# A decoder layer's expert stage: the third step from the end adds into the even sum, and the odd sum is loaded two steps sooner

## The chip, the cores and the metric

The kernel runs on one core of one Trainium2 chip. The metric is device time in microseconds (us). Three runs of the kernel before were timed; their median is 560.97 us.

## The reference

One decoder layer over 2 x 1024 tokens of width 256: self-attention, cross-attention on a context of 64 rows, and a mixture of 16 experts of which every token takes 4; after each part the residual is added and a layer norm taken. What matters here is the last part:

```python
def body(acc, expert):
    w1e, b1e, w2e, b2e, ce = expert
    hmid = jax.nn.gelu(x @ w1e + b1e, approximate=False)
    return (acc + (hmid @ w2e + b2e) * ce[:, None], None)
out, _ = jax.lax.scan(body, jnp.zeros_like(x), (w1, b1, w2, b2, c.T))
...
x = _layernorm(x + _L0_ffn_ref(x, ...))
```

The kernel doesn't compute every expert for every token: it sends each token to its four experts and adds the weighted results up again, token by token.

## The kernel before, in words

**Steps.** After routing, the tokens of each expert lie in a DRAM table in groups of 256 rows. One step t takes one group through its expert: SyncE (SP) loads the rows and the expert's two weight matrices, TensorE (PE) turns the rows and runs two matmul chains, each product as three passes over split operands, ScalarE (ACT) and VectorE (DVE) split operands and apply the gelu, and ACT scales the result into `yb` (`y_out`, L1460). How many steps there are is known only at run time: `more` pairs beyond PAIRS_LEAST = 16. The trace shows 78 scatters (76 of L715, 2 of L734), two for each step but the last, hence 40 steps, t = 0 to 39, and `more` = 4.

**Two sums.** The results go back through GpSimd (POOL). For each step it turns the token numbers into integers (`home_rows`, the CAST of L699) and issues two scatters, c = 0 and c = 1, each of 128 rows of 256 floats, which add their rows in DRAM (`results`, L715; the second step from the end is `results_halved`, L734). Even steps add into `sums[0]`, which starts as the residual, odd steps into `sums[1]`, which starts as zeros. `st_y[p][c]` counts the landings of sum p, 16 for each scatter. Before its scatters a step waits until the step before it on the same sum has landed, since two scatters in flight could add to one row. As even and odd steps take turns, that wait is for a scatter two steps back. The last step (39) isn't scattered: PE adds it straight into PSUM through one-hot matrices (`chosen`, L1952 on DVE; `add_chosen`, L1227 on PE).

**Order.** Every engine runs its stages in the order that `pipeline_upto` writes out: a prologue, a loop on the hardware, and three closing steps, in which `closing` can put another function in place of a stage, by how many steps it stands from the end. The key (results, 2) is step 38 and (results, 1) is step 39; (results, 3) would be step 37. All of a POOL function's waits stand in POOL's one queue.

**The end.** SP waits for all odd scatters (L533: 19 landings of each c, the last of them step 37's), loads `sums[1]` into `total2` with 4 DMAs of 512 KB (L535), waits for all even scatters (L537: 20 landings, the last of them step 38's), loads `sums[0]` into `total` with 8 DMAs of 256 KB (L530), and then stores the output tiles (L542). DVE adds `total2` into PSUM (L1971) behind `add_chosen`; PE adds `total` on top (`add_even`, L1233); then come DVE's layer norm statistics (L1975, L1980), POOL's power (L747), and ACT's scaling (L1537). Two other waits read the counters that the change touches or delays: ACT's `y_out_halved` (step 38) waits for the landing of step 36 before it overwrites `yb[0]`, and DVE's `home_further` (step 39, L1913) waits for the CAST of step 37.

Of the kernel before, what the change touches and what calls it, by code (L numbers as in the profile page):

```python
# [36 lines left out]
PAIRS_LEAST = LEAST // 2  # L37
# [18 lines left out]
def done(t):  # L56

    return t + 1 + BIAS
# [63 lines left out]
def pipeline_upto(eng, more, stages, closing={}, begin=EARLY_STEPS):  # L122


    depth = max(skew for skew, _ in stages)
    first = EARLY_STEPS + depth + depth % 2 + 2

    for t in range(first):
        for skew, fn in stages:
            if t - skew >= begin:  # L130
                fn(t - skew, (t - skew) % 2, (t - skew) // 2)
    with eng.Fori(first // 2, PAIRS_MOST) as i:
        with eng.If(i < more + PAIRS_LEAST):
            for q in range(2):
                for skew, fn in stages:
                    par = (q - skew) % 2
                    fn(i * 2 + (q - skew), par, i + (q - skew - par) // 2)
    for q in range(depth):
        for skew, fn in stages:
            if q < skew:  # L140
                par = (q - skew) % 2
                closing.get((fn, skew - q), fn)(more * 2 + (2 * PAIRS_LEAST + q - skew), par, more + (PAIRS_LEAST + (q - skew - par) // 2))


def decoder_layer(nc, x, ctx, mask, qkv_w, qkv_b, out_w, out_b, wq, wk, wv, wo,
# [3 lines left out]
    sums = [nc.dram_tensor(f"expert_sum{p}", [TOKENS + SLOT, D], F32, kind="Internal").ap() for p in range(2)]  # L149
# [5 lines left out]
    with ExitStack() as stack:  # L155
        names = []

        def sem(name):
            return stack.enter_context(nc.semaphore(name))
# [129 lines left out]
        def sbl(name, shape, dt=F32):  # L289
            return sb(name, shape, dt, late)  # L290
# [25 lines left out]
        home_row = sbl("home_row", [P, 2, 2], U32)  # L316
# [8 lines left out]
        yb = sbl("yb", [P, 2, 2, D])  # L325
# [26 lines left out]
        passed = sem("passed")  # L352
# [29 lines left out]
        st_y = [[sem(f"st_y{p}{c}") for c in range(2)] for p in range(2)]  # L382
# [34 lines left out]
        def _(sp):  # L417
# [107 lines left out]
            more = sp.value_load(more_pairs[0:1, 0:1], min_val=0, max_val=PAIRS_MOST - PAIRS_LEAST)  # L525
# [4 lines left out]
                sp.dma_start(total[:, 2 * m:2 * m + 2], sums[0][m * 2 * P:(m + 1) * 2 * P, :].rearrange("(a p) d -> p a d", p=P)).then_inc(pair_in[m], 16)  # L530

            for c in range(2):
                sp.wait_ge(st_y[1][c], more * 16 + 16 * (PAIRS_LEAST - 1))  # L533
            for m in range(NT // 4):
                sp.dma_start(total2[:, 4 * m:4 * m + 4], sums[1][m * 4 * P:(m + 1) * 4 * P, :].rearrange("(a p) d -> p a d", p=P)).then_inc(odd_in[m], 16)  # L535
            for c in range(2):
                sp.wait_ge(st_y[0][c], more * 16 + 16 * PAIRS_LEAST)  # L537
            for m in range(NT // 2):
                load_even(m)
            for m in range(NT // 2):  # L540
# [6 lines left out]
        def _(pool):  # L547
# [140 lines left out]
            closing = [(4, dispatch_first), (3, root2), (4, dispatch_rest)]  # L688
# [7 lines left out]
            def home_rows(t, p, k):  # L696
                pool.wait_ge(hmon, done(t))
                pool.sem_inc(passed, 1)
                pool.tensor_copy(home_row[:, p], home_on[:, p, :, E]).then_inc(hmrow, 1)  # L699
# [19 lines left out]
            def no_results(t, p, k):  # L719
                pass  # L720

            def results_halved(t, p, k):

                for c in range(2):
                    pool.wait_ge(st_y[p][c], 16 * k)
                home_rows(t, p, k)
                pool.wait_ge(hmrow, done(t))
                for c in range(2):
                    if c == 0:
                        pool.wait_ge(yok_part, 1)  # L730
                    else:
                        pool.wait_ge(yok, done(t))
                    pool.sem_inc(passed, 1)
                    pool.indirect_dma_start(  # L734
                        out=sums[p], out_offset=bass.IndirectOffsetOnAxis(ap=home_row[:, p, c:c + 1], axis=0),
                        in_=yb[:, p, c], in_offset=None, compute_op=ALU.add).then_inc(st_y[p][c], 16)

            pool.wait_ge(tb, 1)
            more = pool.value_load(more_pairs[0:1, 0:1], min_val=0, max_val=PAIRS_MOST - PAIRS_LEAST)
            pipeline_upto(pool, more, [(3, results)], closing={(results, 2): results_halved, (results, 1): no_results}, begin=0)  # L740


            for m in range(NT // 2):
# [1267 lines left out]
```

## Time and profile before

| What | us |
|---|---|
| three timed runs | 562.51, 560.94, 560.97 |
| median | 560.97 |
| span of the profiled execution, first to last instruction | 569.5 |
| PE busy in it | 537.2 (94%) |
| POOL busy in it | 307.2 (54%) |
| last scatter (step 38, c = 1) issued, landed | 541.49, 549.54 |

The span is that of one profiled execution. No time from outside is recorded for that execution; the span alone is 8.5 us above the median of the timed runs, so an absolute time isn't read off it, only differences are carried over to the median. Starts are counted in us from the first instruction.

### The profile page before, as it was taken

What the parts mean: (1) busy time and instruction counts of PE and PEld (TensorE: products, weight loads), DVE (VectorE), ACT (ScalarE), POOL (GpSimd) and SP (SyncE); (2) the same over time, 40 slices, a digit from 0 to 9 for tenths busy, and PEclk for the clock granted to TensorE, in tenths of its full rate; (3) what the DMA queues carried; (4) which work ended last, traced back from release to release, by engine and by line L of the source; (5) the groups of instructions that cost most, each with busy time, mean ns of one, the idle gap of its engine ahead of it and who ended that gap; (6) DMA issues with size and microseconds to landing.
All of it is one profiled execution on the core that took longest, in us unless ns stands there. A gap on an engine that the chain in (4) does not pass through costs nothing.

```text
span 569.5 us, 14216 instructions
## 1 busy us (share of the span) xinstructions
PE 537.2 (94%) x4048; PEld 498.0 (87%) x4048; DVE 392.7 (69%) x833; ACT 324.1 (57%) x658; POOL 307.2 (54%) x322
## 2 busy tenths in 40 slices
PE   6999999999998999989889999999999999999983
PEld 4988988898887987878777899999999999999861
DVE  2645655556567777778453698888888888878675
ACT  2424334334344655545365687877887877887605
POOL 6650111001112666665657468887888887787713
PEclk9999999999999999999999999999999999999998
DMA  8799999990000232323869999999999999999486
GB/s 264 250 384 386 384 387 386 385 361 1 1 1 1 84 122 84 103 79 119 297 196 255 272 256 274 261 253 264 268 260 259 264 256 263 271 257 243 46 247 211
DMA packets 91558, 127.49 MB, mean 224 GB/s; under 512 B 6708, under 2 KB 62708, under 8 KB 91528
## 3 DMA queue, kind: packets, MB, share of 16 engines
q1 hardware_dynamic: 76328, 107.23, 57.9%
q0 software_dynamic: 14304, 19.67, 16.9%
q10 hardware_dynamic: 896, 0.23, 0.2%
q8 instruction: 14, 0.23, 0.2%
q14 instruction: 16, 0.13, 0.1%
HBM read 62.59 MB, written 64.52 MB: 223 GB/s over the span
## 4 chain that ended last, share of the span: by engine, by line
PE 82%; DVE 6%; DMA 3%; issue 2%; another core or an unknown queue 2%; ACT 2%; POOL 1%; SPq 0%; ACTq 0%; POOLq 0%; DVEq 0%
PE ps L394 19%; PE ps L395 18%; PE ps L396 18%; PE ps L909 3%; PE ps L1171 3%; PE ps L1104 2%; PE ps L982 2%; PE ps L1090 2%; PE ps L945 2%; PE ps L966 2%; PE ps L974 1%; DMA expert_sum<-yb,home_row 1%; PE ps L1033 1%; PE ps L1026 1%
## 5 line engine op out<-in xcount | busy, mean ns | idle before, releaser
L715 POOL DMA_INDIRECT expert_sum<-yb,home_row x76 | 154.8, 2036 | 50.9 <-POOL home_row L699 23.1
L394 PE MATMUL ps<-gT_h,w_h 128*128 128x256 f32 x288 | 83.6, 290 | 1.3 <-issue 1.3
L394 PE MATMUL ps<-w_h,h_h 128*128 128x256 f32 x288 | 81.0, 281 | 0.7 <-DVE h_l L1923 0.7
L395 PE MATMUL ps<-w_l,h_h 128*128 128x256 f32 x288 | 81.5, 283 | 0.0
L396 PE MATMUL ps<-w_h,h_l 128*128 128x256 f32 x288 | 81.4, 283 | 0.0
L396 PE MATMUL ps<-gT_h,w_l 128*128 128x256 f32 x288 | 80.6, 280 | 0.0
L395 PE MATMUL ps<-gT_l,w_h 128*128 128x256 f32 x288 | 80.5, 279 | 0.0
L654 POOL DMA_INDIRECT expert_rows<-x_all,idx x64 | 63.8, 997 | 27.1 <-issue 20.7
L1494 ACT ACTIVATE hf<-ps,b1s 128x256 f32<-128x256 f32 x140 | 54.9, 475 | 28.1 <-PE ps L396 27.2
L1923 DVE TENSOR_TENSOR h_l<-hf,h_h 128x1024 fp32r<-128x1024 f32 x35 | 42.9, 1226 | 31.9 <-ACT h_h L1501 31.8
L634 POOL TENSOR_SCALAR ve<-mv 128x1 f32<-128x1 f32 x16 | 3.5, 218 | 111.4 <-DVE mv L1660 111.4
L394 PEld LDWEIGHTS ps<-gT_h,w_h 128*128 128x128 f32 x288 | 54.3, 188 | 1.5 <-issue 1.5
L394 PEld LDWEIGHTS ps<-w_h,h_h 128*128 128x128 f32 x288 | 54.6, 189 | 0.9 <-DVE h_l L1923 0.9
L395 PEld LDWEIGHTS ps<-gT_l,w_h 128*128 128x128 f32 x288 | 54.3, 188 | 0.0
L396 PEld LDWEIGHTS ps<-gT_h,w_l 128*128 128x128 f32 x288 | 54.1, 188 | 0.0
L395 PEld LDWEIGHTS ps<-w_l,h_h 128*128 128x128 f32 x288 | 54.1, 188 | 0.0
L396 PEld LDWEIGHTS ps<-w_h,h_l 128*128 128x128 f32 x288 | 54.0, 188 | 0.0
L699 POOL CAST home_row<-home_on 128x2 uint32<-128x2 f32 x35 | 44.9, 1283 | 4.2 <-DVE home_on L1913 4.2
L1897 DVE TENSOR_TENSOR w_l<-w1f,w_h 128x1024 fp32r<-128x1024 f32 x36 | 44.1, 1226 | 1.2
L1902 DVE TENSOR_TENSOR w_l<-w2f,w_h 128x1024 fp32r<-128x1024 f32 x36 | 43.8, 1217 | 1.2 <-ACT w_h L1485 1.2
L1485 ACT ACTIVATE w_h<-w2f 128x1024 fp32r<-128x1024 f32 x36 | 38.4, 1067 | 0.7 <-DMA w2f<-in_L_ffn_w 0.7
L1501 ACT ACTIVATE h_h<-hf 128x1024 fp32r<-128x1024 f32 x35 | 37.1, 1060 | 1.1
(300 smaller groups left out, 1425.6 us busy)
## 6 DMA issues: line engine op xcount, KB each, us to landing
expert_rows<-zeros SPq DMA_DIRECT2D x32, 1152.0 KB, 14.4
w1f<-in_L_ffn_w SPq DMA_DIRECT2D x40, 512.0 KB
w2f<-in_L_ffn_w SPq DMA_DIRECT2D x40, 512.0 KB
xg<-expert_rows SPq DMA_DIRECT2D x40, 288.0 KB
expert_sum<-zeros SPq DMA_DIRECT2D x10, 256.0 KB, 9.8
x_all<-in_x SPq DMA_DIRECT2D x8, 256.0 KB, 7.4
expert_sum<-x_all SPq DMA_DIRECT2D x8, 256.0 KB
total<-expert_sum SPq DMA_DIRECT2D x4, 512.0 KB, 7.3
```

Of the source, the lines that this page charges most:

```text
L394: pe.matmul(o, ah, bh, start=first, stop=False)
L395: pe.matmul(o, ah, bl, start=False, stop=False)
L396: return pe.matmul(o, al, bh, start=False, stop=last)
L654: pool.indirect_dma_start(out=xg_dram, out_offset=bass.IndirectOffsetOnAxis(ap=idx[:, t, r:r + 1], axis=0), in_=x_all[:, p * TPB + tile_of ...
L699: pool.tensor_copy(home_row[:, p], home_on[:, p, :, E]).then_inc(hmrow, 1)
L715: pool.indirect_dma_start(out=sums[p], out_offset=bass.IndirectOffsetOnAxis(ap=home_row1[:, t, c:c + 1] if early else home_row[:, p, c:c + ...
L1485: act.activation(w2_h[:, p], w2f[:, p], ACT.Copy).then_inc(w2h, 1)
L1494: ins = act.activation(hf[:, p, j], ps[:, 2 + 2 * p + j // 2, (j % 2) * SLOT:(j % 2 + 1) * SLOT], ACT.Gelu, bias=b1s[:, j, ds(t, 1)])
L1501: act.activation(h_h[:, p], hf[:, p], ACT.Copy).then_inc(hh, 1)
L1897: dve.tensor_tensor(w1_l[:, p], w1f[:, p], f(w1_h[:, p]), ALU.subtract).then_inc(w1l, 1)
L1902: dve.tensor_tensor(w2_l[:, p], w2f[:, p], f(w2_h[:, p]), ALU.subtract).then_inc(w2l, 1)
L1923: dve.tensor_tensor(h_l[:, p], hf[:, p], f(h_h[:, p]), ALU.subtract).then_inc(hl, 1)
```

## The change

Step 37 gets a function of its own. Its scatters go to `sums[0]`, and before its CAST it waits until the even step before it (36) has landed. Step 38 now waits for one landing more of `sums[0]`, that of step 37. `sums[1]` is complete when step 35 has landed, and SP loads it from then on; the load of `sums[0]` waits for 21 landings instead of 20.

```diff
             for c in range(2):
-                sp.wait_ge(st_y[1][c], more * 16 + 16 * (PAIRS_LEAST - 1))
+                sp.wait_ge(st_y[1][c], more * 16 + 16 * (PAIRS_LEAST - 2))
             for m in range(NT // 4):
                 sp.dma_start(total2[:, 4 * m:4 * m + 4], ...).then_inc(odd_in[m], 16)
             for c in range(2):
-                sp.wait_ge(st_y[0][c], more * 16 + 16 * PAIRS_LEAST)
+                sp.wait_ge(st_y[0][c], more * 16 + 16 * (PAIRS_LEAST + 1))
...
+            def results_crossed(t, p, k):
+                for c in range(2):
+                    pool.wait_ge(st_y[0][c], 16 * k + 16)
+                home_rows(t, p, k)
+                pool.wait_ge(hmrow, done(t))
+                pool.wait_ge(yok, done(t))
+                pool.sem_inc(passed, 1)
+                for c in range(2):
+                    pool.indirect_dma_start(
+                        out=sums[0], out_offset=bass.IndirectOffsetOnAxis(ap=home_row[:, p, c:c + 1], axis=0),
+                        in_=yb[:, p, c], in_offset=None, compute_op=ALU.add).then_inc(st_y[0][c], 16)
+
             def results_halved(t, p, k):
                 for c in range(2):
-                    pool.wait_ge(st_y[p][c], 16 * k)
+                    pool.wait_ge(st_y[0][c], 16 * k + 16)
                 home_rows(t, p, k)
...
-            pipeline_upto(pool, more, [(3, results)], closing={(results, 2): results_halved, (results, 1): no_results}, begin=0)
+            pipeline_upto(pool, more, [(3, results)], closing={(results, 3): results_crossed, (results, 2): results_halved, (results, 1): no_results}, begin=0)
```

## Rows read from the trace of the kernel before

**Rows 1.** The page: its span, and the chain by engine.
```profile
span 569.5 us, 14216 instructions
...
PE 82%; DVE 6%; DMA 3%; issue 2%; another core or an unknown queue 2%; ACT 2%; POOL 1%; SPq 0%; ACTq 0%; POOLq 0%; DVEq 0%
```

**Rows 2.** The chain that ended last, its end: start us, us, what.
```profile
541.49 8.05 DMA expert_sum<-yb,home_row
...
549.61 0.37 SPq L530
```

**Rows 3.** The timeline of SP: start us, us, queue, line, operation.
```profile
539.58 3.50 SPq L535 DMA_DIRECT2D total<-expert_sum  x4
```

**Rows 4.** The timeline of POOL, steps 35 to 38, and step 4's cast and first scatter.
```profile
522.41 1.81 POOL L715 DMA_INDIRECT expert_sum<-yb,home_row  x1 [0.30 <-DMA expert_sum<-yb,home_row]
...
525.79 2.45 POOL L715 DMA_INDIRECT expert_sum<-yb,home_row  x1 [0.81 <-POOL home_row L699]
528.55 1.81 POOL L715 DMA_INDIRECT expert_sum<-yb,home_row  x1 [0.30 <-issue]
529.79 1.31 POOL L699 CAST home_row<-home_on 128x2 uint32<-128x2 f32 x1
533.91 1.55 POOL L715 DMA_INDIRECT expert_sum<-yb,home_row  x1 [2.80 <-ACT yb L1460]
535.77 1.54 POOL L715 DMA_INDIRECT expert_sum<-yb,home_row  x1 [0.30 <-issue]
...
538.87 2.32 POOL L734 DMA_INDIRECT expert_sum<-yb,home_row  x1 [0.84 <-ACT yb L1471]
541.49 1.54 POOL L734 DMA_INDIRECT expert_sum<-yb,home_row  x1 [0.30 <-issue]
...
326.54 0.19 POOL L699 CAST home_row<-home_on 128x2 uint32<-128x2 f32 x1 [4.16 <-DVE home_on L1913]
```

**Rows 5.** Both scatters of step 37 by their line: us from issue to landing.
```profile
DMA to landing us min/median/max: 3.8/3.8/3.8
```

**Rows 6.** Three stretches: start:end, length, busy by engine, PEclk, DMA share, GB/s.
```profile
527.30:527.80 0.50, 0.50 (x6) 0.50 (x5) 0.50 (x2) 0.50 (x2) 0.50 (x1) 1.00 0.02 2
530.50:532.50 2.00, 1.34 (x11) 1.34 (x12) 0.58 (x1) 0.23 (x1) 0.61 (x1) 1.00 0.60 66
532.50:535.90 3.40, 3.40 (x31) 3.40 (x31) 1.41 (x2) 3.04 (x7) 1.68 (x2) 1.00 0.00 0
```

**Rows 7.** The timeline of DVE from step 36's scatters on, and beside step 4's cast.
```profile
525.59 1.23 DVE L1897 TENSOR_TENSOR w_l<-w1f,w_h 128x1024 fp32r<-128x1024 f32 x1
...
529.86 1.23 DVE L1923 TENSOR_TENSOR h_l<-hf,h_h 128x1024 fp32r<-128x1024 f32 x1 [0.92 <-ACT h_h L1501]
...
534.18 1.23 DVE L1902 TENSOR_TENSOR w_l<-w2f,w_h 128x1024 fp32r<-128x1024 f32 x1 [0.91 <-ACT w_h L1485]
535.99 0.69 DVE L1930 TENSOR_TENSOR h_l<-hf,h_h 128x512 fp32r<-128x512 f32 x1 [0.59 <-ACT h_h L1515]
537.31 0.69 DVE L1930 TENSOR_TENSOR h_l<-hf,h_h 128x512 fp32r<-128x512 f32 x1 [0.63 <-ACT h_h L1515]
...
538.54 2.36 DVE L1952 TENSOR_TENSOR chosen<-column,away 128x1024 fp32r<-128x1024 f32 x2
...
542.40 2.35 DVE L1952 TENSOR_TENSOR chosen<-column,away 128x1024 fp32r<-128x1024 f32 x2
...
326.48 0.69 DVE L1918 TENSOR_TENSOR gT_l<-ps,gT_h 128x512 fp32r<-128x512 f32 x1
```

**Rows 8.** The timeline in the tail: PE's last chosen matmul, DVE's last odd adds and statistics.
```profile
551.24 0.28 PE L1227 MATMUL ps<-y_l,chosen 128*128 128x256 f32 x1
...
550.76 1.50 DVE L1971 TENSOR_TENSOR ps<-ps,total 128x512 f32<-128x512 f32 x2 [0.40 <-DMA total<-expert_sum]
...
560.98 0.76 DVE L1975 BATCH_NORM_STATS2 tbn<-ps 128x6 f32<-128x256 f32 x2
...
562.13 0.76 DVE L1975 BATCH_NORM_STATS2 tbn<-ps 128x6 f32<-128x256 f32 x2
```

## The prediction, made blind

> **What bounds the kernel now.** I read the page first. PE carries 82% of the chain that ended last [rows 1]; the change touches no instruction ahead of step 37's scatters, so that part keeps its time. Then the chain's end: PE hands over to the last scatter, step 38's c = 1. It is issued at 541.49 and lands 8.05 us later, at 549.54; SP starts loading the even sum at 549.61, 0.07 us after, and the tail hangs on that load [rows 2]. So the time hangs on one moment, the last scatter's landing; call it X = 549.54. From X to the end of the span are 20.0 us. Third, why 8.05 us: step 37's scatters took 3.8 us each from issue to landing [rows 5], with the DMA engines idle in the 3.4 us before [rows 6]. With a duration of 1.54 us [rows 4], that is 2.2 us after the instruction's end; step 38's c = 1 needed 8.05 - 1.54 = 6.5. What differs is SP's load of the odd sum, 4 x 512 KB issued from 539.58 on [rows 3]. That collision costs 4.3 us on the path, and the change moves it.
>
> **What is removed.** The odd load starts once step 35 has landed. Its c = 1 was issued at 522.41 [rows 4]; the engines are idle at 527.3 to 527.8 [rows 6]. I take 527.8, so the load moves from 539.6 to 527.8. With the scatter beside it, it took about 10 us (539.58 to 549.54); from 527.8 that ends at 537.8, before step 38 scatters. Alone this gives 4.3 us. SP has nothing else queued behind these waits, and the weights are all loaded.
>
> **What is added.** POOL's turns break up. Today step 37 waits for 35, two steps back. Now 37 waits for 36, and 38 for 37, and each wait stands ahead of the CAST, so one turn is: landing, wake, cast, scatter, scatter, landing. Nothing is queued on POOL behind but step 38 and the tail's powers. The prices:
>
> - wake: 0.1 us, from SP's 0.07 [rows 2].
> - cast: 0.19 us when POOL and DVE leave it alone (at 326.54), 1.31 at 529.79 [rows 4]. That one ended at 531.10, DVE's h_l at 531.09 [rows 7]. I read this as DVE's two-input operations on SBUF holding POOL up until they end; a DVE operation that reads PSUM (326.48) ran beside the cast of 0.19 without holding it [rows 4, 7].
> - cast to first scatter: 0.82; between scatters: 0.30 [rows 4].
> - scatter: 1.54 us. It also waits for the port at its start alone: the one at 525.79 ended at 528.24, 1.42 after DVE's w_l ended at 526.82, while the one at 533.91 ran 1.55 straight through the w_l that began at 534.18 [rows 4, 7]. So a scatter that starts inside such an operation ends 1.42 after it.
> - end of c = 1 to landing: 2.2 us on idle engines.
>
> **The unknown** is when step 36 lands, since the odd load now falls on it: c = 1 is issued at 528.55 and ends at 530.36 [rows 4]. Bounds: 2.2 us after, as for step 37 with no load (the 0.60 share at 530.5 to 532.5 followed by nothing says it lands at 532.6 today [rows 6]), and 6.5, as for step 38. Step 38's c = 1 ended 3.45 us after SP's first load; step 36's ends 530.36 - 527.8 = 2.5 after. Nearer the loaded row, in proportion: 2.2 + 4.3 x 2.5 / 3.45 = 5.3. So L = 535.7.
>
> **The sum**, against DVE's operations as they stand today [rows 7]. Wake 535.8, cast to 536.0 (h_l begins at 535.99). First scatter at 536.8, DVE free until 537.31: ends 538.35. Second at 538.65, inside the first of two `chosen` operations (538.54, 2.36 for both, so a boundary at 539.7): ends 539.7 + 1.42 = 541.1. Lands 543.3. Wake 543.4, inside the third `chosen`, which ends at 543.6: cast done 543.65. First scatter at 544.5, inside the fourth, which ends at 544.75: ends 546.2. Second at 546.5, beside additions into PSUM, which don't hold it: ends 548.0. X = 550.2, **0.7 us later**. The 4.3 us won is spent by two turns of 7.5 us each in series. Other waits: ACT's for step 36 was reached at about 537, after 535.7, so it costs nothing (from L = 537 on it would, with over 1 us of slack behind it); DVE's for step 37's cast was passed at 537.9, after 536.0. The tail is taken as unchanged, 20.0 us: DVE's odd adds end at 552.26, and without waits for DMA they still end near 552.2, since PE's last `chosen` matmul ends at 551.52 and an add of 0.7 follows it [rows 8]. That gives 560.97 + 0.7 = **561.7 us**. The span of 569.5 is 8.5 above the median, so only the difference is carried over; 0.3% of the median, about what a measurement of this kernel can tell from no change, is 1.7 us.
>
> **A rule against the trace.** The row says that step 38's c = 1 took 6.5 us to land beside the load, as if it stood behind it. Fair turns would give less: the scatter keeps the engines busy for 0.60 x 2.0 = 1.2 us [rows 6], so one load packet for each of its own at most doubles that: 2.2 + 1.2 = 3.4, and L = 533.8. The Trainium skill, page "DMA: Bandwidth & Descriptors", section "Queues, rings and completion order", has each DMA engine go round between the queues that have work, a packet at a time. By that rule the sum would be rival 1's; the 6.5 us speak against it.
>
> **Rivals.**
>
> 1. *Fair turns*, L = 533.8. Cast done by 534.1; first scatter 534.9, held to 535.4, ends 536.8; second 537.1, ends 538.65, lands 540.85; cast 541.1 between the `chosen` pairs; first scatter 542.0 to 543.5, second 543.8, held to 544.75, ends 546.2. X = 548.4: -1.1, **559.9**. For it: the load starts slowly and step 36 is ahead of part of it. Still within 0.3%. 0.20.
> 2. *No collision at all*, L = 532.6. Step 37 scatters as today [rows 4], lands 539.5; cast 539.8 at the boundary, scatters end 542.3 and 545.0, X = 547.2. The tail can't follow by 2.3 us: DVE's odd adds still end at 552.26, its statistics start at 552.3 at the earliest, and at 1.15 us a pair (560.98 to 562.13) the eighth starts at 552.3 + 7 x 1.15 = 560.35 instead of 562.13 [rows 8]. Gain 1.8, **559.2**. Against it: 2 MB right beside the scatter. 0.10.
> 3. *Slower: the cast costs 1.3 us in either turn*, as at 529.79, though POOL wakes from idle and DVE is between operations [rows 4, 7]. From L = 535.7: cast to 537.1, scatters 537.9 (held to 538.0) to 539.45 and 539.75, held to 540.9, to 542.3; lands 544.5; cast to 545.9; scatters 546.7 to 548.3 and 548.6 to 550.1; X = 552.3: +2.8, **563.8**. It decides once step 37's c = 1 misses 539.7. 0.17.
> 4. *Step 36 lands last of all*, L = 537.8, with the load's last rows, as step 38 does today. Step 37 then scatters where 38 does today, to 541.2 and 543.0, lands 545.2; cast 545.5; scatters to 547.85 and 549.7; X = 551.9: +2.4, **563.4**. 0.10.
>
> That the change doesn't do what it says is excluded by the counts: 40 steps, 18 odd landings by step 35, 21 even ones with 37 and 38.
>
> **How the numbers follow.** The forecast, with its split between a boundary met or missed (X from 549.1 to 550.5), has 0.43. Within 0.3%: forecast and rival 1, 0.63. Faster: rival 2, 0.10. Slower: rivals 3 and 4, 0.27. The range runs from rival 2's 559.2 to rival 3's 563.8 and leaves out what lies beyond both.
>
> **What the changed profile would show.** Right: SP's odd load near 527.8; step 37's cast near 536 at about 0.2 us; step 38's c = 1 issued near 546.5 and landing about 3.7 us later; the even load at 550.2; DVE's odd adds without a wait for DMA; a tail of 20 us. Wrong: a cast at 533 (no collision), casts of 1.3 us, a scatter far longer than the DVE operation at its start explains, a last landing still near 8 us, or a tail that gains more than its start moves.

## The result: 564.91 us, 0.67% slower

| | before | changed |
|---|---|---|
| median us (four runs each) | 561.15 | 564.91 (563.38 to 567.13) |
| ratio, 95% interval | | 1.0067 [1.0046, 1.0088] |

That is 3.8 us more (2.6 to 4.9), against 0.7 forecast and a range that ended 2.8 above. The forecast called it no change.

The profiled executions can't be laid over each other from the start: in the one of before the whole end lies 10.5 us later than in a second profile of the same kernel (e1 below; PE was busy for 81.2 us of the 90 from 200 to 290, and for 89.1 in the changed kernel), far ahead of the change. So everything below counts from one common instruction, **S**, the issue of step 36's second scatter (528.55 before [rows 4], 520.61 after). The page of the changed kernel, its span and its chain by engine:

```profile
span 565.1 us, 14216 instructions
...
PE 55%; issue 17%; DMA 11%; POOL 10%; DVE 3%; ACT 2%; POOLq 1%; ACTq 0%; SPq 0%; DVEq 0%
```

Before, PE carried 82% and DMA 3% [rows 1]. These shares don't measure the change: the chain of the changed kernel is now followed back through POOL's earlier steps too, where the program is the same, and of DMA's 11% (62 us) only 18.4 us lie behind S. What bears on the change is its end: from step 36 on, scatters in series are the chain. Its pieces (start, us, what):

```profile
520.61 7.18 DMA expert_sum<-yb,home_row
...
528.09 0.20 POOL home_row L699
...
530.95 4.62 DMA expert_sum<-yb,home_row
...
535.87 1.06 POOL home_row L699
...
539.59 3.81 DMA expert_sum<-yb,home_row
...
543.47 2.79 DMA total<-expert_sum
...
546.39 5.47 PE ps L1246 x6
```

Step 36 lands at S + 7.2, step 37 at S + 15.0, step 38 at 543.40, S + 22.8; before, the last landing was at 549.54, S + 21.0 [rows 2]. The last scatter itself now takes 3.81 us instead of 8.05: the odd load is out of its way. SP's timeline shows where it went:

```profile
519.66 2.52 SPq L535 DMA_DIRECT2D total<-expert_sum  x4
...
543.47 3.95 SPq L530 DMA_DIRECT2D total<-expert_sum  x8
```

It starts 0.95 us ahead of S (11.0 us behind S before [rows 3, 4]), and step 36 pays for it: it lands when most of the load is through (a stretch from S to that landing; 282 GB/s for 7.2 us are 2.0 MB, the scatters' own among them, the load is 2.1; in the 1.2 us behind the landing the DMA engines move 0.3 MB more):

```profile
520.60:527.80 7.20, 5.94 (x50) 5.74 (x49) 3.04 (x4) 4.33 (x8) 1.81 (x1) 1.00 0.98 282
```

POOL's two turns, and DVE's operations that they meet:

```profile
528.09 0.19 POOL L699 CAST home_row<-home_on 128x2 uint32<-128x2 f32 x1 [5.67 <-DMA expert_sum<-yb,home_row]
529.10 1.55 POOL L731 DMA_INDIRECT expert_sum<-yb,home_row  x1 [0.82 <-POOL home_row L699]
530.95 2.35 POOL L731 DMA_INDIRECT expert_sum<-yb,home_row  x1 [0.30 <-issue]
535.87 1.05 POOL L699 CAST home_row<-home_on 128x2 uint32<-128x2 f32 x1 [2.56 <-DMA expert_sum<-yb,home_row]
537.73 1.55 POOL L747 DMA_INDIRECT expert_sum<-yb,home_row  x1 [0.81 <-POOL home_row L699]
539.59 1.54 POOL L747 DMA_INDIRECT expert_sum<-yb,home_row  x1 [0.30 <-issue]
```

```profile
530.66 2.36 DVE L1965 TENSOR_TENSOR chosen<-column,away 128x1024 fp32r<-128x1024 f32 x2
...
534.53 2.35 DVE L1965 TENSOR_TENSOR chosen<-column,away 128x1024 fp32r<-128x1024 f32 x2
...
548.48 0.76 DVE L1988 BATCH_NORM_STATS2 tbn<-ps 128x6 f32<-128x256 f32 x2 [4.09 <-PE ps L1246]
```

The scatter at 530.95 starts inside a `chosen` operation and runs 2.35 us; the cast at 535.87 starts inside the last one, which ends at 536.88, and is done at 536.92. That much was forecast. What was not is PE in the tail (timeline, then stretches of 1 us: start:end, length, busy by engine, PEclk, DMA share, GB/s):

```profile
543.38 0.28 PE L1240 MATMUL ps<-y_l,chosen 128*128 128x256 f32 x1
546.39 10.18 PE L1246 MATMUL ps<-total,ident 128*128 128x512 f32 x16 [2.74 <-DMA total<-expert_sum]
```

```profile
544.00:545.00 1.00, 0.00 (x0) 0.00 (x0) 0.39 (x1) 0.00 (x0) 0.00 (x0) 1.00 0.44 49
545.00:546.00 1.00, 0.00 (x0) 0.00 (x0) 0.00 (x0) 0.00 (x0) 0.00 (x0) 0.88 1.04 365
546.00:547.00 1.00, 0.60 (x1) 0.50 (x2) 0.00 (x0) 0.00 (x0) 0.00 (x0) 0.50 0.72 230
...
551.00:552.00 1.00, 1.00 (x2) 0.47 (x2) 0.54 (x5) 0.69 (x2) 0.49 (x1) 0.50 0.54 188
552.00:553.00 1.00, 1.00 (x3) 0.26 (x2) 0.97 (x6) 0.33 (x1) 0.21 (x1) 0.71 0.06 19
```

PE ends its one-hot products and stands still for 2.74 us until the first tile of the even sum is there. The granted clock falls to 0.50, the lower level (1.2 GHz), until about 552.6, and the first six additions take 5.47 us, 0.91 each.

### The profile page after: what moved, and what is told of

It is laid out like the page before. It is cut to its first block, busy times and chain, and to the rows that moved or that the text cites. A ratio compares the mean times of both kernels' runs of the same rounds, so it can differ in the third digit from the quotient of the medians.

```text
span 565.1 us, 14216 instructions
## 1 busy us (share of the span) xinstructions
PE 539.7 (96%) x4048; PEld 501.0 (89%) x4048; DVE 392.3 (69%) x833; ACT 323.9 (57%) x658; POOL 307.9 (54%) x322
## 4 chain that ended last, share of the span: by engine, by line
PE 55%; issue 17%; DMA 11%; POOL 10%; DVE 3%; ACT 2%; POOLq 1%; ACTq 0%; SPq 0%; DVEq 0%
DMA expert_sum<-yb,home_row 9%; PE ps L394 8%; PE ps L396 8%; PE ps L395 8%; POOL home_row L699 5%; PE ps L995 4%; POOL expert_sum L715 4%; PE ps L922 3%; PE ps L1103 3%; PE ps L958 3%; PE ps L1117 3%; PE ps L979 2%; PE ps L987 2%; PE ps L1039 1%; PE ps L1043 1%
## 5 line engine op out<-in xcount | busy, mean ns | idle before, releaser
L715 POOL DMA_INDIRECT expert_sum<-yb,home_row x74 | 151.6, 2049 | 47.8 <-POOL home_row L699 23.2
```

Source lines behind the costliest of these rows:

```text
L715: pool.indirect_dma_start(out=sums[p], out_offset=bass.IndirectOffsetOnAxis(ap=home_row1[:, t, c:c + 1] if early else home_row[:, p, c:c + ...
```

## The experiments

All runs in one table. "Landing" is the last scatter's, "first add" is PE's first addition of the even sum; both are rows of each run's profile less its S (where the landing isn't a row of its own, SP's load of the even sum starts 0.07 us behind it). "Difference" is the ratio's excess times 561.5 us, "clock" the mean granted clock of all timed runs of the kernel (0.9941 to 0.9945 for before).

| run | ratio, 95% interval | difference us | landing S+ | first add S+ | clock |
|---|---|---|---|---|---|
| before, profile shown | | | 21.0 | 23.8 | |
| before again (e1) | | | 21.0 | 24.0 | 0.995 |
| changed | 1.0067 [1.0046, 1.0088] | +3.8 | 22.8 | 25.8 | 0.990 |
| changed again (e9) | 1.0066 [1.0045, 1.0086] | +3.7 | 22.9 | 25.9 | 0.9908 |
| e2 six fillers | 1.0062 [1.0042, 1.0082] | +3.5 | 22.8 | 28.0 | 0.9946 |
| e5 three fillers | 1.0040 [1.0027, 1.0053] | +2.2 | 22.8 | 25.8 | 0.9941 |
| e3 casts first | 1.0022 [1.0003, 1.0042] | +1.2 | 22.4 | 25.4 | 0.9935 |
| e4 late odd load | 1.0008 [0.9987, 1.0029] | +0.4 | 22.3 | 25.3 | 0.9937 |
| e6 step 37 apart | 0.9976 [0.9963, 0.9989] | -1.3 | 16.7 | 22.8 | 0.9938 |
| e7 odd load, increment behind 38 | 0.9997 [0.9982, 1.0012] | -0.2 | 20.4 | 23.3 | 0.9948 |
| e8 odd load, increment behind 37 | 1.0022 [1.0004, 1.0041] | +1.2 | 21.8 | 24.6 | 0.9934 |
| e10 odd load, memset behind 38 | 1.0041 [1.0026, 1.0055] | +2.3 | by 17.3 | 25.9 | 0.9924 |
| e11 odd load, memset behind 37 | 1.0003 [0.9988, 1.0018] | +0.2 | 20.2 | 23.1 | 0.9940 |
| e12 = e11 and e3 | 1.0004 [0.9994, 1.0014] | +0.2 | 20.6 | 23.5 | 0.9944 |

**e1, the kernel before once more,** gives a profile that ran like the timed ones.

> The kernel before once more, for a profile of the same day. Times are counted from S, the issue of step 36's second scatter. Theory A (two causes: the last scatter lands 1.8 us later because steps 36, 37 and 38 stand in series, and the tail behind it is 1.7 us longer because TensorE has stood still and starts it at half clock): last landing at S + 21.0, end of the span 20.0 us after it, clock 1.00 through the tail. Theory B (the tail of the changed kernel is longer by chance of that one profile): the tail of this run varies too, 20 to 21.7 us.

One run, 561.15 us, span 559.3; S is 518.01. PE's timeline in the tail and a stretch of it:

```profile
540.71 0.28 PE L1227 MATMUL ps<-y_l,chosen 128*128 128x256 f32 x1
542.03 1.95 PE L1233 MATMUL ps<-total,ident 128*128 128x512 f32 x4 [1.04 <-DMA total<-expert_sum]
```

```profile
542.00:543.00 1.00, 0.97 (x3) 0.52 (x4) 0.00 (x0) 0.00 (x0) 0.00 (x0) 1.00 0.57 168
```

Two facts hold here and in the changed kernel. PE's last one-hot product ends at S + 23.0 in either (540.99 - 518.01; 543.66 - 520.61). And the first add starts 3.0 us behind the last landing (542.03 - 539.02; 546.39 - 543.40). So the first add stands at S + 23.0 or at landing + 3.0, whichever is later. Here PE waits 1.04 us, keeps 1.00, and an add takes 0.49 us. In the first profile of the kernel before it waits 0.87, and there the last of what it waits for is an odd add of DVE, which ends 0.13 us ahead of it (552.26 [rows 8]):

```profile
552.39 1.96 PE L1233 MATMUL ps<-total,ident 128*128 128x512 f32 x4 [0.87 <-DVE ps L1971]
```

**e2, e5: keep PE at work in its wait.** Behind the one-hot products come six (e2) or three (e5, shown) products with a matrix of zeros, which POOL clears ahead of the steps, added into the first bank.

```diff
+            pe.wait_ge(blank_ok, 1)
+            pe.wait_ge(odd_in[0], 16)
+            pe.wait_ge(odd_ok, 1)
+            for i in range(3):
+                pe.matmul(ps[:, 0], ones[:], total2[:, 0:2].rearrange("p a d -> p (a d)"), start=False, stop=False, skip_group_check=True)
```

> The changed kernel with six TensorE products of a zero block (2.6 us at full clock) added into a finished bank between the one-hot products and the even adds. Theory A: the granted clock stays at 1.00 through the even adds, the first statistics start 4.0 us after the last landing instead of 5.1, the span ends 20.0 us after it instead of 21.7; 1.7 us below the changed kernel, ratio to the kernel before about 1.003. Rival (the tail is longer because the even tiles come in later or slower): no gain, ratio about 1.0065, first statistics 5 us after the last landing.

> As the kernel with six products of zeros, with three (0.88 us each there, so 2.7 us in all), which fit into TensorE's pause of 2.7 us. Theory A (the clock costs the tail 1.2 to 1.7 us): clock 1.00 through the even adds, first statistics about 4.0 us after the last landing, span's end 20.0 to 20.3 after it; ratio to the kernel before 1.003 to 1.004. Rival (the long filler showed it: keeping TensorE busy gains nothing): ratio 1.006.

e2 missed: six took 5.31 us and pushed the first add to S + 28.0, so the clock (1.00, mean 0.9946) was kept at the price of the time. In e5 three take 2.74 us. PE's timeline and one stretch:

```profile
541.86 2.74 PE L1259 MATMUL ps<-total,ones 128*128 128x512 f32 x6
544.88 1.95 PE L1247 MATMUL ps<-total,ident 128*128 128x512 f32 x4 [0.28 <-DMA total<-expert_sum]
```

```profile
545.00:546.00 1.00, 1.00 (x3) 0.52 (x4) 0.00 (x0) 0.00 (x0) 0.00 (x0) 1.00 0.78 222
```

The landing and the first add stand where they stand in the changed kernel, the additions are back at 0.49 us, the mean clock at 0.9941, and 1.5 us of the 3.7 are gone. The two intervals overlap slightly (1.0045 to 1.0086 against 1.0027 to 1.0053); with the clock rows beside them the fall of the clock is shown as a cause, its size only roughly.

**e3: the casts of steps 37 and 38 ahead of the wait for the landing.**

```diff
                 for c in range(2):
-                    pool.wait_ge(st_y[0][c], 16 * k + 16)
+                    pool.wait_ge(st_y[1][c], 16 * k)
                 home_rows(t, p, k)
+                for c in range(2):
+                    pool.wait_ge(st_y[0][c], 16 * k + 16)
```

> The changed kernel, but the casts of steps 37 and 38 stand ahead of the wait for the landing before, so that only the two scatters follow a landing. Theory A: the casts (0.19 and 1.05 us, with 0.8 us behind each) leave the chain; the last scatter lands at S + 20.6 to S + 21.8 instead of S + 22.8, TensorE stands still for under 1.8 us before the even adds and keeps its clock, the tail is 20.0 us; ratio to the kernel before 0.999 to 1.002. Rival (the landings alone make the chain long, the casts count for their 0.2 us): last landing at S + 22.4, tail 21.7 us, ratio 1.006.

The landing is the rival's, the ratio lies between the two. The landing came only 0.4 us sooner: step 36 landed at S + 8.5, and a scatter now starts 0.76 us after the landing that it waits for (1.31 in the changed kernel), so little more than half a microsecond of each turn went. The time fell by 2.5 us, more than the first add's 0.4 explains; the mean clock rose to 0.9935, so the rest may lie there.

**e4: the crossing, with the odd load where it was,** behind step 37's landing: the series of scatters without the collision with step 36.

```diff
-                sp.wait_ge(st_y[1][c], more * 16 + 16 * (PAIRS_LEAST - 2))
+                sp.wait_ge(st_y[0][c], more * 16 + 16 * PAIRS_LEAST)
```

> The changed kernel, but the odd sum is loaded when step 37 has landed, about as late as in the kernel before: the series of steps alone, without the early load. Theory A: step 36 lands 4.0 us after its issue instead of 7.2, step 37 at about S + 11, but step 38's second scatter meets the odd load and needs about 8 us: last landing at S + 24, tail at half clock; ratio 1.008. Rival (the early load's collision with step 36 is the whole loss): last landing near S + 20, ratio 1.000 or below.

Step 36 lands at S + 4.0 and step 37 at S + 10.8; then the load meets step 38 as before. SP's timeline and the end of the chain:

```profile
529.06 2.99 SPq L535 DMA_DIRECT2D total<-expert_sum  x4
```

```profile
532.32 8.17 DMA expert_sum<-yb,home_row
```

The landing is late, as theory A had it, but the ratio is near the rival's: the series alone costs nothing that the runs can tell (1.0008, -0.7 to +1.6 us), though its first add stands 1.4 us later than before and the clock falls in its profile.

**e6: the early odd load without the series.** From the kernel before: the odd load waits for step 35, and step 37 adds into a third sum that nobody reads, so its results are missing from the output. The zeros of that sum are stored early, behind those of the second.

```diff
-                sp.wait_ge(st_y[1][c], more * 16 + 16 * (PAIRS_LEAST - 1))
+                sp.wait_ge(st_y[1][c], more * 16 + 16 * (PAIRS_LEAST - 2))
...
+                        out=sums[2], out_offset=bass.IndirectOffsetOnAxis(ap=home_row[:, p, c:c + 1], axis=0),
+                        in_=yb[:, p, c], in_offset=None, compute_op=ALU.add).then_inc(st_z[c], 16)
```

> The early load without the series: step 37 adds into a third sum that nobody reads (its results are left out of the output, and its zeros are stored in the idle stretch after the start), step 38 waits for step 36 as in the kernel before, the odd sum is loaded when step 35 has landed. Theory A (the series of landings makes the last one late): step 36 lands S + 7.3, step 38's second scatter is issued at S + 13 and lands about 3.8 us later on idle queues, S + 16.8, 4.2 us before the kernel before; the end follows by no more than 1.8 us, since DVE's odd adds end behind TensorE; ratio 0.997. Rival (the early load itself costs the time): ratio 1.004 or more.

The landing comes 4.3 us sooner, as the prediction's "What is removed" had it, but the time falls by 1.3. The chain's end:

```profile
533.98 7.79 PE ps L1245 x64
541.77 0.87 PE ps L1251 x2
542.67 0.77 DVE tbn L1993 x2
```

DMA is gone from it: PE goes from its one-hot products straight to the additions. However early the landing, the first add can't stand ahead of S + 23, about 1 us ahead of today's. So neither half of the change costs this time by itself: the early load gains 1.3, the series costs nothing that e4 can tell, and both together cost 3.7. The load falls on a scatter that steps 37 and 38 now wait for in turn, while in e6 the chain doesn't pass through step 36.

**e7, e8, e10, e11: the odd load at other places.** SP waits for a mark that POOL sets behind the scatters of step 38 (e7, e10, on the kernel before) or 37 (e8, e11, on the changed one): a semaphore increment, or a memset of one column.

```diff
+            sp.wait_ge(sent, 1)
             for m in range(NT // 4):
                 sp.dma_start(total2[:, 4 * m:4 * m + 4], ...)
...
+                pool.sem_inc(sent, 1)
```

> The kernel before, with SP's odd load held back until POOL has issued step 38's second scatter: no series, no collision. Theory A: odd load at about S + 13 to S + 14.5 instead of S + 11; the last scatter lands at S + 17 to S + 19 instead of S + 21; odd and even loads follow each other without a gap, and the tail is held by DVE and TensorE alone; ratio 0.997 to 0.999. Rival (the 8 us of the last scatter is not the odd load's doing, or the later odd load holds DVE up by as much): ratio 1.000 or above.

> The changed kernel, with the odd load held back until POOL has issued step 37's scatters. Theory A (a chain of three landings, of which one meets the load): step 36 lands S + 4.0, step 37 meets the load only at its end, the load is nearly done when step 38 scatters: last landing S + 19 to S + 21; ratio 0.998 to 1.001. Rival (whatever lies beside the load costs the same 3 to 4 us, wherever it is put): last landing S + 22.3 as with the load at step 37's landing, ratio 1.001 to 1.003.

Both missed their aim. In e7 SP's load (first fence) starts while POOL's first scatter of step 38 runs (second fence) and ahead of the second:

```profile
530.15 2.12 SPq L536 DMA_DIRECT2D total<-expert_sum  x4
```

```profile
529.49 2.32 POOL L735 DMA_INDIRECT expert_sum<-yb,home_row  x1 [0.84 <-ACT yb L1473]
532.11 1.54 POOL L735 DMA_INDIRECT expert_sum<-yb,home_row  x1 [0.31 <-issue]
```

The increment, written behind both scatters, had run ahead of the second. The collision stayed: the last landing took 7.47 us. In e8 the load began 1.54 us ahead of step 37's second scatter, which took 6.98 us to land. That repeats the changed kernel's collision one step later, at a third of the price.

With a memset as the mark:

```diff
-                pool.sem_inc(sent, 1)
+                pool.memset(ones[:, 0:1], 0.0).then_inc(sent, 1)
```

> The kernel before, with the odd load held back until a small POOL operation behind step 38's second scatter has run (the earlier try let SP go before the scatter was issued). Theory A (the last scatter's 8 us are the collision with the odd load): odd load at about S + 14.9, last landing at S + 16.8 to S + 17.5; DVE's odd adds now wait for the odd tiles, about 1 us; end held by DVE; ratio 0.997 to 0.999. Rival (what is won on the landing is lost on the later odd tiles): ratio 1.000 to 1.003.

> The changed kernel, with the odd load held back until a small POOL operation behind step 37's second scatter has run (the earlier try let SP go before that scatter was issued, and it landed 7.0 us after its issue). Theory A (three landings in series, none of them beside the load): step 36 lands at S + 4.0, step 37 about S + 11, the load runs from S + 9.5 to S + 16, step 38's scatters at S + 12 to S + 15.8 meet its end at most: last landing S + 18 to S + 20, ratio 0.998 to 1.000. Rival (step 38 meets the load as a whole): last landing S + 22, ratio 1.001 to 1.003.

e10 frees the last scatter, but DVE's odd adds now wait for the load and PE for them (timelines of DVE and PE):

```profile
538.27 1.30 DVE L1973 TENSOR_TENSOR ps<-ps,total 128x512 f32<-128x512 f32 x2 [3.14 <-DMA total<-expert_sum]
```

```profile
544.81 4.08 PE L1235 MATMUL ps<-total,ident 128*128 128x512 f32 x5 [2.91 <-DVE ps L1973]
```

It is 2.3 us slower, more than either expectation had; PE waits 2.91 us there, and its clock falls too. e11 meets no scatter closely: step 36 lands at S + 4.0, step 37 at S + 11.0, step 38 at S + 20.2, and PE goes on with no gap to speak of, in its chain:

```profile
534.86 7.79 PE ps L1242 x64
542.65 0.04 issue
542.69 1.11 PE ps L1248 x2
```

The crossing is then no slower than the kernel before (1.0003).

**e9, the changed kernel again** beside e10 and e11, repeats the result.

> The changed kernel once more, beside the two below, for a closer ratio and a second look at its tail. Theory A: last landing S + 22.8, the clock at 0.50 through the first even adds, first statistics 5.1 us and the span's end 21.3 to 21.7 us after the landing; ratio 1.005 to 1.008. Rival (the clock's fall was chance of one profile): clock 1.00, ratio 1.003 to 1.004.

Step 36 landed at S + 7.4, the last scatter at S + 22.9; PE stood still for 2.85 us, and the clock fell to 0.50. Two things differ from the first profile. The clock was at 0.50 for only 3.4 us, against 6.8, so the tail is shorter than theory A had it: 20.6 us from the last landing to the end of the span, not 21.3 to 21.7. And of POOL's two turns now the first is the long one (8.6 us from landing to landing; the second takes 6.9). POOL's timeline, and PE's:

```profile
526.11 0.49 POOL L699 CAST home_row<-home_on 128x2 uint32<-128x2 f32 x1 [5.95 <-DMA expert_sum<-yb,home_row]
...
529.61 2.58 POOL L731 DMA_INDIRECT expert_sum<-yb,home_row  x1 [0.30 <-issue]
534.67 0.19 POOL L699 CAST home_row<-home_on 128x2 uint32<-128x2 f32 x1 [2.48 <-DMA expert_sum<-yb,home_row]
```

```profile
544.24 8.84 PE L1246 MATMUL ps<-total,ident 128*128 128x512 f32 x16 [2.85 <-DMA total<-expert_sum]
```

**e12: e11 with the casts of e3,** in search of a version that beats both.

> The changed kernel with both remedies that gave something back: SP's odd load waits for a small POOL operation behind step 37's second scatter, and the casts of steps 37 and 38 stand ahead of the wait for the landing. With S the issue of step 36's second scatter. My theory (the landings in series and a tail that products of TensorE end): step 36 lands at S+4.0, step 37 at S+11.0, step 38's first scatter starts 0.8 us after that, at about S+11.8, the second is held by a chosen operation to end at S+16.5, so the last landing comes at about S+19.0, 1.1 us before the S+20.15 of the version with the cast behind the wait. But in that version TensorE's last one-hot product already ended only 0.04 us before the first even add, so the earlier landing buys at most some tenths of a microsecond: ratio 0.998 to 1.000, the granted clock 1.00 in the tail, and no version of the crossing beats the kernel before by more than 0.3%. Rival: the time follows the last landing, 1.1 us or more off, and the ratio is 0.996 to 0.998. A second rival: the odd load, now in flight when step 38's scatters land, holds their landing as it does in the kernel before, the last landing is at S+21 or later and the ratio is 1.002 or more.

It doesn't (1.0004). Step 38's second scatter, issued earlier, meets the odd load after all (from 527.11):

```profile
532.13 6.54 DMA expert_sum<-yb,home_row
```

The load starts 9.1 us behind S, in place of 8.9 in e11, and the scatter, issued 1.1 us earlier, falls on it: what the casts give the load takes back.

## Why the prediction was wrong

- **What is removed: the rows right, their worth not.** The odd load moved to S - 0.95 (forecast S - 0.75), the last scatter lands in 3.8 us. But "alone this gives 4.3 us" isn't so: in e6 the landing comes 4.3 us sooner and the time falls by 1.3, since PE's one-hot products end at S + 23.0 whatever the scatters do. Rival 2 had put such a cap on the gain (1.8), the main line hadn't.
- **The unknown, L: the number right, the rule behind it not.** Step 36 was forecast to land at 535.7, S + 7.15; it landed at S + 7.18 and S + 7.4. But the forecast let the wait grow with the time by which the scatter's end lies behind the load's first issue, and between the runs it doesn't: 2.76 us behind, 5.4 us from end to landing (here); 2.47 behind, 5.6 (e9); 2.33 behind, 6.7 (e3). So part of this hit is luck. Fair turns (rival 1) would have been S + 5.3. The Trainium skill, page "DMA: Bandwidth & Descriptors", section "Queues, rings and completion order", has each DMA engine alternate by packets between queues that have work. The estimate that the prediction drew from it, a price of at most one load packet for each of the scatter's, isn't what the traces show. Four scatters issued 1 to 3.3 us after a load's first issue (here, e4, e7, e8) landed 8.1 to 11.4 us after that issue, when most or all of the 2 MB was through, as the stretch above shows for this one. That is near to rival 4, which had step 36 land with the load's last rows, though here 0.3 MB was still to come, and the landing is 2 us ahead of rival 4's.
- **The mechanism of the turns: right.** The cast took 0.19 us where no two-input operation of DVE was running at its start; scatter and cast were held to the end of one where it was. The Trainium skill, page "SBUF — State Buffer", section "Who interferes with whom", says that a DVE instruction with two SBUF inputs contends with a GpSimd instruction that reads SBUF; the scatter of 2.35 us and the cast of 1.05 us agree. Rival 3 (casts of 1.3 us in either turn) came nearest in time, 563.8, but no cast of the two turns took 1.3 us in the profiles of this chain (0.19 to 1.05 in the changed kernel, e2, e5 and e9); rivals 1 and 2 didn't happen.
- **"wake: 0.1 us": mis-sized, and one boundary more was missed for it.** From landing to the cast's start are 0.30 us in either turn (527.79 to 528.09; 535.57 to 535.87). In "The sum" the cast of step 38 was to wake inside the third `chosen`, which was to end 0.3 us after the landing. It woke past that end, waited for the fourth, and the second turn took 7.8 us instead of 6.9. The last landing came at S + 22.8 instead of S + 21.65: 1.8 us later than before, not 0.7. The prediction's own split between a boundary met or missed reached only to 550.5, S + 21.95. In e2, e5 and e9 the boundary is missed one turn earlier: step 36 lands 0.2 to 0.3 us behind the forecast, the cast starts 0.30 us later, now inside the `h_l` that in the first profile began 0.03 us after it, and takes 0.5 to 0.6 us; step 37's second scatter then starts at S + 11.2, just past the boundary at 539.7 (S + 11.15) on which rival 3 turned, and is held for 2.58 us. The first turn takes 8.6 us there and the second 6.9; the last landing is again at S + 22.8 to 22.9.
- **"The tail is taken as unchanged, 20.0 us": the step that failed outright.** PE's end of the one-hot products was a row (551.52) and doesn't move with the scatters; every microsecond of a later landing is one more of PE standing still, 0.9 to 1.0 us before and 2.7 after. The clock fell, the first add took 0.9 us, and from the first add to the end of the span are 18.7 us (17.7 in e9) instead of 17.1 (569.5 - 552.39) or 17.3 in e1. The forecast followed the landing alone and put the clock at nothing; without the clock's fall (e5) the change costs 2.2 us, inside the stated range.

In the profiles the later landing is 1.8 to 1.9 us, and the longer tail behind the first add 1.4 to 1.6 (first profile, the slowest of its four runs) or 0.4 to 0.6 (e9): from S to the end of the span the changed kernel takes 44.5 and 43.5 us, the kernel before 41.0 and 41.3 (e1), against 3.8 (2.6 to 4.9) more in the runs. The first add's place (23.9 in the kernel before) by itself gives the other runs' differences to within 1.0 us: 1.9 for e5 (2.2 measured), -1.1 for e6 (-1.3), 2.0 for e10 (2.3), 4.1 for e2 (3.5); for the changed kernel it gives 1.9 to 2.0 and 1.7 to 1.9 are left. e5 puts about 1.5 of that down to the clock, the two profiles 0.4 to 1.6; its size is known no better. Open stays why e11 and e12, whose first add is 0.8 and 0.4 us earlier than before, aren't faster, why e4, whose first add is 1.4 later, is hardly slower, and what of e3's gain is clock: in e3 and e4 the profile shows a fall as well, yet the mean clock over their runs is above that of the changed kernel.

## What to carry to other kernels

A transfer that is moved away from the last scatter can land on an earlier one; ask first whether the chain passes through that one, above all if the same edit puts the scatters in series. When a landing moves, set it against the time at which its consumer runs out of other work, in either direction: that gives the cap of a gain (about 1 us here, of 4.3; e6 measured 1.3) and the idle time in which TensorE may lose its clock. A turn whose wait ends within a few tenths of a microsecond of another engine's boundary should carry both outcomes in the range.

## What the runs showed of the hardware

- A scatter of 128 rows beside a load of 2 MB lands only when most or all of the load is through: step 36's here took 7.18 us from issue to landing and step 37's in e8 6.98, against 3.8 alone. In e12 the load had begun 5.0 us earlier, and the scatter still took 6.5.
- A semaphore increment in POOL's queue behind a scatter doesn't wait for it: in e7 SP had gone on by 530.15, 1.96 us ahead of the second scatter's issue. A memset with an increment of its own, behind the scatter, came when the scatter's instruction was done (not its landing): SP's load started at 533.64 in e10, 0.09 us after the end of the memset and 0.21 after that of the scatter issued at 531.89.
- PE's clock stayed at 1.00 through waits of 0.87 and 1.04 us (before, e1) and 1.62 us (e8), and fell to 0.50 behind waits of 2.27 (e4), 2.39 (e3), 2.74 and 2.85 (the changed kernel) and 2.91 us (e10); it came back while the additions ran, after 3.4 us at 0.50 in e3, e4, e9 and e10 and 6.8 in the first profile of the changed kernel.
